# Constant bf16 products put into TensorE's waits in the front of a one-layer language-model tower

## What was changed

TensorE gets a helper, `idle_products(n, dst)`: n products of a constant bf16 128x128 tile of ones with itself, 512 columns each, into a PSUM bank that is free at that time and is overwritten later by a product that starts anew. They stand at ten places: 15 ahead of the first transposes (after `s_frac`, VectorE's fraction of a turn), 1 ahead of the first product with u, 4 ahead of group 0's output product, 12 ahead of group 0's second transposes, 3 ahead of group 2's, 1 ahead of group 3's output product, 3 and 1 around the second `find_ends`, 1 between the first two tile transposes and 2 behind the third. So that the constant is there in time, its memset moves on GpSimd from behind the first eight gathers to ahead of them, with a semaphore of its own. Nothing that is computed changes.

```diff
--- before.py
+++ after.py
@@ -209,7 +209,7 @@
 
         s_tok = sem("s_tok"); s_prm = sem("s_prm"); s_pos_in = sem("s_pos_in"); s_bc = sem("s_bc")
         s_rw = sem("s_rw"); s_b2 = sem("s_b2"); s_w = sem("s_w");
-        s_ktab = sem("s_ktab"); s_rooth = sem("s_rooth"); s_ident = sem("s_ident"); s_pool = sem("s_pool"); s_const = sem("s_const")
+        s_ktab = sem("s_ktab"); s_rooth = sem("s_rooth"); s_ident = sem("s_ident"); s_pool = sem("s_pool"); s_ones = sem("s_ones"); s_const = sem("s_const")
         s_dve = sem("s_dve"); s_act = sem("s_act")
         s_gath = [sem(f"s_gath{g}") for g in range(NG)]
         s_frac = sem("s_frac"); s_trig = sem("s_trig"); s_radius = sem("s_radius"); s_decay = sem("s_decay")
@@ -301,16 +301,16 @@
             pool.wait_ge(s_pool, 1)
             gp.affine_select(out=ident[:, :], in_=ident[:, :], compare_op=ALU.not_equal, fill=1.0, base=0,
                              pattern=[[-1, P]], channel_multiplier=1).then_inc(s_ident, 1)
+            gp.memset(ones_b[:, :], 1.0).then_inc(s_ones, 1)
             pool.wait_ge(s_tok, 16)
             gather(0)
             gather(1)
-            gp.memset(ones_b[:, :], 1.0).then_inc(s_pool, 1)
             gp.iota(iota_e[:, :, :], [[0, GT], [1, NE]], base=0, channel_multiplier=0,
                     allow_small_or_imprecise_dtypes=True).then_inc(s_pool, 1)
             gp.iota(seen[:, 0, :], [[REGION // P, NE]], base=1, channel_multiplier=0,
                     allow_small_or_imprecise_dtypes=True).then_inc(s_pool, 1)
             gp.memset(one_row[:, :], 1.0).then_inc(s_pool, 1)
-            pool.wait_ge(s_pool, 5)
+            pool.wait_ge(s_ones, 1)
             gp.affine_select(out=before[:, :], in_=ones_b[:, :], compare_op=ALU.is_gt, fill=0.0, base=0,
                              pattern=[[1, P]], channel_multiplier=-1).then_inc(s_pool, 1)
             gp.affine_select(out=upto[:, :], in_=ones_b[:, :], compare_op=ALU.is_ge, fill=0.0, base=0,
@@ -330,7 +330,7 @@
             gp.iota(iota_p[:, :], [[0, 1]], base=0, channel_multiplier=1,
                     allow_small_or_imprecise_dtypes=True).then_inc(s_pool, 1)
             gp.memset(pad[:, :], 0.0).then_inc(s_pool, 1)
-            pool.wait_ge(s_pool, 14)
+            pool.wait_ge(s_pool, 13)
             for k in range(K):
                 gp.iota(rows[:, k, :, D:D + 1].bitcast(I32).rearrange("p (g j) o -> p g (j o)", j=GT),
                         [[GW, NG], [1, GT]], base=k * TOKENS, channel_multiplier=GT).then_inc(s_const, 1)
@@ -1015,6 +1015,11 @@
                     if c == 1 and j % 2 == 1:
                         ins.then_inc(s_y, 1)
 
+            def idle_products(n, dst):
+                for _ in range(n):
+                    te.matmul(dst[:, :], ones_b[:, :], ones_b[:, None, :].to_broadcast([P, GT, P]),
+                              start=True, stop=True)
+
             def turn_last_x():
                 g = NG - 1
                 pe.wait_ge(s_xnT, 2 * g)
@@ -1066,18 +1071,24 @@
                                     start=False, stop=(k == K - 1))
                 ins.then_inc(s_pos, 1)
 
+            pe.wait_ge(s_ones, 1)
+            pe.wait_ge(s_frac, 1)
+            idle_products(15, ps_xT[1])
             pe.wait_ge(s_ident, 1)
             turn_u(0)
             pe.wait_ge(s_bbar, 2)
             te.transpose(ps_bT[:, 0:P], bbar[:, 0, :], ident[:, :])
             te.transpose(ps_bT[:, P:2 * P], bbar[:, 1, :], ident[:, :]).then_inc(s_bbarTp, 1)
+            idle_products(1, ps_xT[1])
             b_times_u(0)
             turn_u(1)
             skipped(0)
+            idle_products(4, ps_xT[1])
             rotated(0, 0)
             rotated(0, 1)
             b_times_u(1)
             skipped(1)
+            idle_products(12, ps_xT[1])
             turn_x(0)
             logits(0)
             rotated(1, 0)
@@ -1126,14 +1137,20 @@
             b_times_u(3)
             find_ends(0)
             skipped(3)
+            pe.wait_ge(s_xnT, 4)
+            idle_products(3, ps_xT[1])
             turn_x(2)
             logits(2)
             list_tiles(0)
+            pe.wait_ge(s_rotin, NG)
+            idle_products(1, ps_vs)
             rotated(3, 0)
             rotated(3, 1)
             positions(2)
             count_rows(1)
+            idle_products(3, ps_vs)
             find_ends(1)
+            idle_products(1, ps_vs)
 
             def turn(i):
                 pe.wait_ge(s_xt[i], 16)
@@ -1199,11 +1216,14 @@
             pe.wait_ge(s_table, 2)
             pe.wait_ge(s_w, 16 * NE)
             turn(0)
+            idle_products(1, ps_vs)
             turn(1)
             first(0)
             for i in range(NTILES):
                 if i + 2 < NTILES:
                     turn(i + 2)
+                if i == 0:
+                    idle_products(2, ps_vs)
                 if i == 0:
                     turn_last_x()
                 if i + 1 < NTILES:
```

## The computation

```python
def reference(x, W, b, Lambda_re, Lambda_im, B, C, D, log_step, router_w, router_b, fc1_w, fc1_b, fc2_w, fc2_b):
    h = jnp.take(W.T, x, axis=0) + b + positional_encoding          # x: 8 x 256 tokens, 128 features
    u = layernorm(h)
    Lambda_bar = exp(Lambda * step); B_bar = ((Lambda_bar - 1) / Lambda)[:, None] * B_tilde   # 64 complex states
    Bu = einsum('blh,ph->blp', u, B_bar)
    xs = associative_scan(diagonal recurrence with Lambda_bar, over Bu, axis=1)
    h = h + gelu(2 * einsum('blp,hp->blh', xs, C_tilde).real + D * u)
    x = layernorm(h)
    logits = einsum('btd,ed->bte', x, router_w) + router_b           # 8 experts
    topk_val, topk_idx = top_k(logits, 2); weights = softmax(topk_val)
    cw = einsum('btk,btke->bte', weights, one_hot(topk_idx))
    h1, h2 = split(einsum('btd,efd->btef', x, fc1_w) + fc1_b, 2)     # 256 hidden units
    y = einsum('bteh,edh->bted', silu(h1) * h2, fc2_w) + fc2_b
    return h + einsum('bted,bte->btd', y, cw)
```

## Where the time went without the edit

| | |
|---|---|
| median of 3 runs (lowest to highest) | 166.19 us (164.38 to 166.77) |
| profiled execution, its own time / its span | 166.44 us / 164.7 us |
| busy: TensorE, VectorE, GpSimd, ScalarE | 118.1, 115.1, 94.1, 73.6 us |
| mean granted TensorE clock | 0.838 of full speed |

### Its profile

How to read it: one execution, slowest core, us unless ns; L and a number is a source line. 1 busy time by engine, 2 the same in 40 slices (tenths; PEclk the granted TensorE clock), 3 DMA queues, 4 the chain that set the end, 5 groups by cost and what they waited for, 6 DMA issues and landing times.

```text
span 164.7 us, 3439 instructions
## 1 busy us (share of the span) xinstructions
PE 118.1 (72%) x764; PEld 100.5 (61%) x764; DVE 115.1 (70%) x479; ACT 73.6 (45%) x236; POOL 94.1 (57%) x114
## 2 busy tenths in 40 slices
PE   0001877759889948678999899999999999990000
PEld 0000447439559528656997789897789999980000
DVE  1899676997797789686275776676677888740183
ACT  3033841074661151166053557665566777760000
POOL 4778779000377677077437777777764666774000
PEclk9999996995795985555558999999999999999555
DMA  4311115940071451234134114434430111110894
GB/s 120 100 48 46 50 50 137 197 195 0 20 233 43 107 184 49 63 83 102 51 85 101 56 53 115 115 100 113 105 83 25 41 32 35 50 47 0 294 339 130
DMA packets 15077, 15.65 MB, mean 95 GB/s; under 512 B 2979, under 2 KB 11685, under 8 KB 15058
## 3 DMA queue, kind: packets, MB, share of 16 engines
q1 hardware_dynamic: 10210, 8.25, 19.3%
q0 software_dynamic: 2784, 5.28, 9.9%
q10 hardware_dynamic: 2064, 1.90, 3.5%
HBM read 9.62 MB, written 6.27 MB: 96 GB/s over the span
## 4 chain that ended last, share of the span: by engine, by line
PE 32%; DVE 22%; POOL 19%; issue 14%; DMA 6%; DVEq 2%; ACT 2%; ACTq 1%; POOLq 0%
POOL res L293 10%; POOL results L365 7%; PE bank L1178 7%; PE bank L1164 6%; PE bank L1154 6%; PE bank L1013 4%; DMA yres<-results 4%; PE bank L1196 3%; DVE stats L597 2%; PE bank L1046 2%; DVE res L595 2%; PE bank L1144 2%; DVEq L711 2%; DVE zst L584 2%; ACT rows L870 1%
## 5 line engine op out<-in xcount | busy, mean ns | idle before, releaser
L354 POOL DMA_INDIRECT sorted_rows<-rows,slot x32 | 32.8, 1026 | 29.0 <-DVE slot L627 20.2
L714 DVE COPY w1b<-w_sb 128x516 f32 x39 | 20.0, 513 | 12.2 <-DVE act_h L725 4.9
L365 POOL DMA_INDIRECT results<-ysb,dest x22 | 21.6, 984 | 11.3 <-issue 8.7
L725 DVE SCALAR_TENSOR_TENSOR act_h<-bank,w1b,sil 128x128 f32<-128x128 f32 x78 | 23.5, 341 | 4.6 <-PE bank L1164 1.6
L1178 PE MATMUL bank<-w_sb,act_h 128*128 x156 | 25.9, 291 | 0.8 <-issue 0.5
L1164 PE MATMUL bank<-xT,w1b 128*128 128x128 f32 x156 | 25.9, 292 | 0.4 <-DVE act_h L725 0.4
L1154 PE MATMUL bank<-xT,w1b 128*128 128x128 f32 x156 | 25.6, 290 | 0.0
L926 ACT ACTIVATE sil<-bank,w1b 128x128 f32<-128x128 f32 x78 | 24.4, 364 | 0.6 <-PE bank L1154 0.6
L917 ACT COPY xT<-bank 128x128 f32<-128x128 f32 x39 | 10.4, 266 | 29.1 <-PE bank L1144 29.1
L365 POOL DMA_INDIRECT results<-ysb,xt x17 | 17.7, 1042 | 9.5 <-ACT ysb L946 7.4
L1178 PEld LDWEIGHTS bank<-w_sb,act_h 128*128 128x128 f32 x156 | 21.8, 202 | 1.6 <-issue 1.5
(11 more groups left out here) (234 smaller groups left out, 187.6 us busy)
## 6 DMA issues: line engine op xcount, KB each, us to landing
w_sb<-w_all SPq DMA_DIRECT2D x8, 386.0 KB, 4.4
xt<-sorted_rows SPq DMA_DIRECT2D x39, 65.0 KB, 1.9
yres<-results SPq DMA_DIRECT2D x4, 256.0 KB, 4.6
yres<-results ACTq DMA_DIRECT2D x4, 256.0 KB, 5.5
sorted_rows<-pad SPq DMA_DIRECT2D x1, 520.0 KB, 6.1
sorted_rows<-rows,slot POOLq DMA_INDIRECT x32, 2.6
out<-res SPq DMA_DIRECT2D x2, 256.0 KB, 2.8
out<-res ACTq DMA_DIRECT2D x2, 256.0 KB, 2.3
```

Source lines behind the costliest of these rows:

```text
L354: gp.indirect_dma_start(sorted_rows[:, :], bass.IndirectOffsetOnAxis(ap=slot[:, k, t:t + 1], axis=0), rows[:, k, t, :], None).then_inc(s_s ...
L365: gp.indirect_dma_start(results[:, :], bass.IndirectOffsetOnAxis(ap=target, axis=0), ysb[i][:, :], None, bounds_check=bound, oob_is_err=Fa ...
L714: v.tensor_copy(w1b[i % 4][:, :], w_sb[:, bass.ds(at, W1)]).then_inc(s_wb, 1)
L725: v.scalar_tensor_tensor(act_h[i % 2][:, q], ps_l[sides(i)][:, q], w1b[i % 4][:, 2 * HID + 2 + c:2 * HID + 3 + c], sil[i % 2][:, q], ALU.a ...
```

## Forecast, written ahead of the run

Bound in turn by gathers (to about 28 us), VectorE's chain with short TensorE waits, and TensorE (about 74.7 to 84.6 us). Terms 2.0 + 3.3, about 5.3 us, times that the clock does hold: 161.0 us, range 157.0 to 166.0.

## Measured

Faster: a run takes 1.9% less time than it did.

| | before | after |
|---|---|---|
| median (lowest to highest), 10 runs each | 166.02 us (164.38 to 167.21) | 162.45 us (161.82 to 163.5) |
| ratio, 95% interval | | 0.9805 (0.9765 to 0.9845) |
| profiled execution, its span | 166.44, 164.7 us | 164.07, 162.3 us |
| its mean granted TensorE clock | 0.838 | 0.887 |

The kernel became 3.6 us faster by the medians. Ratios here leave out runs over 1.5% above the fastest of their kernel, so that one can differ from the ratio of the medians beside it. The profiled execution after, 164.07 us, is the longest of the twelve that have a clock on record (161.82 to 164.07) and has the lowest clock (0.887 to 0.926): its trace probably shows less than the usual gain. The profiled execution before is at the low end of its own kernel too: 0.838, where 44 others on record lie between 0.837 and 0.880.

A forecast was written before the change was run, and what follows sets the result against it.

The forecast's parts named there:

- The products fit the holes: At the added places, 512-column products cost an estimated 0.2 to 0.45 us each and add no work that must be waited for.
- The way to a slower kernel: Ahead of group 0's transposes, 12 lower-clock products take 5 us in a 2.5 us hole: 168 us; chance of slower 0.07.
- Speed gained ahead of the gathers' end is lost: Before 28 us the gathers bound the kernel, so any speed gained there brings nothing.
- VectorE's two waits for the router's positions vanish, about 2 us: Waits of 1.72 and 1.41 us nearly vanish if output products ahead run at full clock; 2.0 us in the sum.
- A hole of some two microseconds: TensorE's clock was said to fall to its lower level after idle gaps of about this length.
- Ten microseconds of TensorE work at half clock, from 74.7 to 84.6 us, shrink by 3 to 4: Unbroken TensorE work there needs 5 to 6 us at full clock, new waits perhaps one; 3.3 us in the sum.
- The tiles only move forward: From 92 us on tiles already run at full clock; their 1.45 us each only start earlier, and GpSimd's scatters can follow.
- The sum of 5.3 us: Total predicted gain: position waits 2.0 plus late TensorE stretch 3.3, times that the clock does hold, giving 161 us.

## Looking back

### Why the direction and the range held, and which terms were too large

The main cause is TensorE's clock, raised by the added activity. With every added product left in its place but cut from 512 to 8 columns, the kernel took 166.18 us, as before (ratio 1.0022, 0.9966 to 1.0077); with 512 columns it takes 162.45 (0.9805). Instructions, waits and the moved memset are the same in both, so they bring nothing by themselves. The granted clock goes with it: 54 runs without added activity (the kernel before and the one with 8 columns) lie between 0.837 and 0.881, the twelve of the changed kernel between 0.887 and 0.926. The time follows the clock also within one kernel: of the 32 runs of the kernel before that its ratios keep, the 7 with a mean clock of 0.838 to 0.840 took 166.3 us in the mean, the 10 at 0.877 to 0.880 took 164.3. The Trainium skill (TensorE: Matmul & The Clock Gate, Part 1) says that the gate's observation runs freely, not from the kernel's start, so that the same kernel changes its clock at other places from run to run. This case agrees in that the mean clock of the unchanged kernel varies, from 0.837 to 0.880; what the observation starts from no run here shows.

- **The products fit the holes.** Right. They were put at 0.2 to 0.45 us each (a quarter of the 1.02 and 1.92 us that this rests on would be 0.26 to 0.48); 12 took 2.75 us (0.23 each), and 15 took 5.31 us (0.35 each) and ended ahead of the first transposes. The way to a slower kernel, 12 slow products that delay the chain, did not come about: the front ran ahead, so they started at 28.63 us and left 2.53 us of hole behind them. They did not hold the clock in this execution: the four transposes at 33.91 us took 1.63 us. That the hole is the reason is likely, not shown; with the 12 products alone they started at 32.33 us, left no hole, and VectorE's wait for the positions of group 0 was 0.48 us.
- **Speed gained ahead of the gathers' end is lost.** Nearly. With only the first 20 products the ratio was 0.9989 (0.9941 to 1.0038), and VectorE's wait for GpSimd's addition grew from 1.16 to 2.15 us. But the changed kernel's trace is 0.64 us ahead at that point, since GpSimd begins that addition earlier (25.53 instead of 26.02 us) and takes less for it (2.49 instead of 2.64 us); the prediction did not name this.
- **VectorE's two waits for the router's positions vanish, about 2 us.** Not as argued. The wait of group 0 grew from 1.72 to 1.98 us, because the clock was at its lower level from 34 to 46 us. The wait of group 1 went from 1.41 us to nothing, but it was also gone with products of 8 columns, where that point came 0.91 us earlier than before; with 512 columns it came 1.15 us earlier, so that, one trace against the other, only 0.24 us are left for the activity. The step that failed is the assumption that products in front of a stretch keep the clock in it: with the first four places alone the clock still fell behind them. A hole of some two microseconds, which the prediction put ahead of each fall, is not needed either: before, the output product at 50.42 us ran at the lower clock (3.49 us; 2.05 us at the same place after) behind a wait of 0.20 us. The size of the term came near by luck: the first four places alone took 164.24 us, 1.7 us below the median of the kernel before (0.9892, 0.9841 to 0.9944), by way of stretches that no run separates.
- **Ten microseconds of TensorE work at half clock, from 74.7 to 84.6 us, shrink by 3 to 4.** The mechanism was right, the term (3.3 us in the sum) too large. In the trace the gain here is 1.5 us (from 1.13 to 2.64 us ahead). Only up to the last group's router products does VectorE wait for TensorE: from the transposes to the result that was 7.06 us before and in all four other executions without the later products' activity, 5.86 after, and 5.14 in an execution with only the later products and the clock full from 72 us on. Behind it VectorE's own chain of choosing, copying weights and listing tiles takes 9.40 us before, 9.15 after, and between 9.14 and 9.40 in every execution traced. TensorE's unbroken busy share at half clock hid that most of its later half was not waited for.
- **The tiles only move forward.** Right: 2.58 us ahead at the fifth tile's gated products, 2.64 at the last scatter. It need not be so: in the execution with the first four places alone the clock fell once more at 89 us, and of 2.18 us ahead at the fifth tile 1.43 were left at the last scatter.

The sum of 5.3 us was made of 2.0 and 3.3; the trace shows 1.1, most of it not due to the products, and 1.5. The medians show more, 3.6 us; that this is because the traced execution has the lowest clock of the twelve is likely, not shown. By runs with one part alone, the first four places bring 1.1% and the last six 1.3% (0.9866, 0.9802 to 0.9929), by their medians 1.7 and 1.8 us; of the last six, the four from 67 us on (seven products) already give 0.9863 (0.9736 to 0.9991). Which of the front's places carries its share was not settled: 12 alone gave 0.9996 (0.9945 to 1.0048), the 20 ahead of them 0.9989.

### What to carry to other kernels

TensorE's idle time can cost more than its length, because the work behind it runs at half clock; products of a constant in the waits can give this back, where something waits for the work behind them (here 512 columns each brought 2%, the same products with 8 columns nothing). Size the gain by the waits for TensorE that end in the stretch, not by TensorE's busy time: where another engine's chain is as long, a doubled clock moves little. And since the clock differs from run to run, compare medians with the mean clock of each run beside them; one trace tells where the clock fell that time.

### What the runs showed of the hardware

With products of 8 columns the moved memset brought nothing, though GpSimd began its addition of embeddings 0.4 us earlier: that addition then met VectorE's last product of the scan. The two engines' lines before (VectorE, then GpSimd), where VectorE started first:

```profile
25.62 0.68 DVE L588 TENSOR_TENSOR zrot<-zst,sinw 128x512 f32<-128x512 f32 x1
...
26.02 2.64 POOL L343 TENSOR_TENSOR res<-res,pos_sb 128x512 f32<-128x512 f32 x2
```

And with products of 8 columns, where the scan's last products come 0.3 us later than before and GpSimd starts first:

```profile
25.92 1.76 DVE L588 TENSOR_TENSOR zrot<-zst,sinw 128x512 f32<-128x512 f32 x1
27.60 0.86 DVE L479 BATCH_NORM_STATS2 stats<-res 128x6 f32<-128x128 f32 x4
...
25.59 3.21 POOL L343 TENSOR_TENSOR res<-res,pos_sb 128x512 f32<-128x512 f32 x2
```

The same VectorE product took 1.76 us instead of 0.68, and the statistics behind it began at 27.60 us, 0.13 us later than before. It took 1.76 us in the three other traces without the first 20 products too. In the changed kernel the scan ends early enough (24.7 us) to be out of the way, so there the first products and the memset help each other:

```profile
23.99 0.68 DVE L588 TENSOR_TENSOR zrot<-zst,sinw 128x512 f32<-128x512 f32 x1
...
25.53 2.49 POOL L343 TENSOR_TENSOR res<-res,pos_sb 128x512 f32<-128x512 f32 x2
```

The Trainium skill (SBUF — State Buffer, "SBUF: two separate sides") says that VectorE with two SBUF inputs and GpSimd lock a shared pair of ports for a whole instruction and that whichever starts first has it; both operations here read two SBUF tiles, and the traces agree: where GpSimd started first VectorE's product took 1.08 us more, and where VectorE started first GpSimd's two additions took 0.15 us more than with VectorE out of the way.

The lower clock can also stay through nearly unbroken work: before, TensorE was busy by the profile all of 78 to 82 us and of 82 to 86 us, at a granted clock of 0.50.
